# Four edits to the order of work in a fused two-layer transformer kernel: first norm, first maxima, expert sums, first turn

### Which function is being tuned?

```python
x = x + attention_A(ln(x))   # 16 heads of 64, low-rank keys and values: latent = h @ w_kv_down
x = x + block_B(ln(x))       # block_B: norm, causal attention (16 heads of 8, rotary), residual, norm, top-2 of 8 experts
x = x + attention_C(ln(x))   # causal attention, 16 heads of 8, output bias
x = x + ffn_D(ln(x))         # silu gate, hidden 384

# the experts inside block_B; capacity is 512 rows for each
gates = softmax(flat @ Wgate);  _, top_inds = top_k(gates, 2)
mask = zeros((N, E), bool).at[arange(N)[:, None], top_inds].set(True)
pos = cumsum(mask.astype(int32), axis=0) * mask - 1
keep = (pos < capacity) & mask
exp_in = zeros((E, capacity, d)).at[e_flat, p_eff].set(flat[t_flat], mode='drop')
exp_out = gelu(exp_in @ W1 + b1) @ W2 + b2
moe = zeros((N, d)).at[t_flat].add(exp_out[e_flat, p_g] * gate[:, None])
```

### What does the change do?

Four things are reordered. (1) DVE no longer waits for the constant tables before the first norm; the fill of VH with ones moves ahead of the tables' loads. (2) In A0, 16 maxima steps are put between the 18 last projections, after six queries. (3) In all three first sets of maxima, turn0 comes after 11 maxima (max10) and no longer after 15. (4) The gathers of batch 0 have a semaphore for each tile, and their sums and norm statistics are taken tile by tile; the sums of batches 2 and 3 move from before C0's first maxima into steps 13 and 23 of the third attention's first two batches. Besides, the running count of earlier tiles in the routing is made by small PE products in place of a serial row of DVE additions, and three routing steps of B2 come later. `small_phases`, `Steps` counts, buffers and semaphores follow suit.

```diff
+FIRST_QUERIES = 2 * ((AHEAD - 1) // PAIR_TILES + 1)
+
+
+def first_order():
+
+    names = ["hT", "lat"] + [f"q{h}" for h in range(FIRST_QUERIES)]
+    later = [f"q{h}" for h in range(FIRST_QUERIES, HEADS)] + [f"v{k}" for k in range(2 * TILES)]
+    for k, name in enumerate(FIRST_MAXIMA):
+        names.append(name)
+        names += later[k * len(later) // len(FIRST_MAXIMA):(k + 1) * len(later) // len(FIRST_MAXIMA)]
+    return names
+
+
 def first_operands():
 
-    return ["hT", "lat"] + [f"q{h}" for h in range(HEADS)] + [f"v{k}" for k in range(2 * TILES)]
+    return [name for name in first_order()[2:] if name[0] in "qv"]
...
-FIRST_MAXIMA = [f"max{m}" for m in range(AHEAD)] + ["turn0"]
+FIRST_TURN = GROUP_TILES + 1
+FIRST_MAXIMA = [f"max{m}" for m in range(FIRST_TURN)] + ["turn0"] + [f"max{m}" for m in range(FIRST_TURN, AHEAD)]
...
-    16, 17, 18, 20, 21, 22, 25, 26)
-
-HOME_STEP = 28
-WEIGHT_STEP = 26
+    16, 17, 18, 20, 21, 22, 25, 28)
+
+HOME_STEP = 31
+COMBINE_STEPS = (13, 23)
+WEIGHT_STEP = 29
...
-            nc.gpsimd.memset(before[:, 0, :], 0.0).then_inc(setup, 1)
-            pool.wait_ge(setup, 4)
+            nc.gpsimd.memset(VH[:, :, :, HD_A:2 * HD_A].bitcast(F32), 1.0).then_inc(ones_filled, 1)
+            pool.wait_ge(setup, 3)
...
+                ).then_inc(gathered[b] if b > 0 else first_gathered[i], 16)
 
             inverse_root(A0, 0, 0)
-            nc.gpsimd.memset(VH[:, :, :, HD_A:2 * HD_A].bitcast(F32), 1.0).then_inc(ones_filled, 1)
...
-            def first_maxima(s, passes, before=None):
-
-                for m in range(AHEAD):
-                    if before is not None:
+            def first_maxima(s, passes, before):
+
+                for name in FIRST_MAXIMA:
+                    if name == "turn0":
+                        turn_max(s, 0, name, 1)
+                    else:
+                        m = int(name[3:])
                         before(m)
-                    max_scores(s, 0, f"max{m}", m, passes)
-                turn_max(s, 0, "turn0", 1)
+                        max_scores(s, 0, name, m, passes)
 
                 s.work.wait_copied(pe, 0, "turn0")
 
...
-            for name in first_operands()[2:]:
-                if name == "v0":
+            for name in first_order()[2:]:
+                if name == "max0":
+                    copied(A0, 0, [f"q{h}" for h in range(FIRST_QUERIES)])
                     A0.work.wait_copied(pe, 0, "lat")
-                (query if name[0] == "q" else value)(A0, 0, int(name[1:]))
+                    pe.wait_ge(loaded_tables, 16 * TABLES)
+                    pe.wait_ge(setup, 3)
+                if name == "turn0":
+                    turn_max(A0, 0, name, 1)
+                elif name[0] == "m":
+                    max_scores(A0, 0, name, int(name[3:]), next_passes)
+                else:
+                    (query if name[0] == "q" else value)(A0, 0, int(name[1:]))
             operands_ready(A0, 0)
-            pe.wait_ge(loaded_tables, 16 * TABLES)
-            pe.wait_ge(setup, 4)
-            first_maxima(A0, passes)
+            A0.work.wait_copied(pe, 0, "turn0")
...
-            def count(s, tiles):
-
-                pe.wait_ge(s.masks.sem, s.masks.at(0, 1))
+            def count(s, tiles, start):
+
                 s.work.wait_free(pe, 0, "count")
                 bank = work[s.work.bank("count")][:, 0:tiles * EXPERTS]
-                pe.matmul(bank, trib[:, :], maskb16[:, 0:tiles, :].rearrange("p i e -> p (i e)"), start=True, stop=False)
-                pe.matmul(bank, onesb[:, :], before16[:, 0:tiles, :].rearrange("p i e -> p (i e)"), start=False, stop=True
-                          ).then_inc(s.work.ready.sem, 1)
+                each = bank.rearrange("p (i e) -> p i e", e=EXPERTS)
+                for j in range(start):
+                    pe.matmul(each, onesb[:, :], maskb16[:, j:j + 1, :].to_broadcast([P, tiles, EXPERTS]), start=j == 0, stop=False)
+
+                pe.wait_ge(s.masks.sem, s.masks.at(0, 1))
+                pe.matmul(each, trib[:, :], maskb16[:, start:start + tiles, :], start=start == 0, stop=False)
+                for d in range(1, tiles):
+                    last = pe.matmul(each[:, d:tiles, :], onesb[:, :], maskb16[:, start:start + tiles - d, :], start=False,
+                                     stop=d == tiles - 1)
+                last.then_inc(s.work.ready.sem, 1)
...
+            def first_maximum(s, step, name):
+
+                if name == "turn0":
+                    turned(s, 0, name, 0)
+                else:
+                    row_maxima(s, 0, name, int(name[3:]))
+                if name == f"max{GROUP_TILES - 1}":
+                    split_maxima(s, 0, step, 0, "max")
+
             def first_maxima(s, step):
-                for m in range(AHEAD):
-                    row_maxima(s, 0, f"max{m}", m)
-                split_maxima(s, 0, step, 0, "max")
-                turned(s, 0, "turn0", 0)
+                for name in FIRST_MAXIMA:
+                    first_maximum(s, step, name)
...
-            dve.wait_ge(setup, 4)
-            dve.wait_ge(loaded_tables, 16 * TABLES)
...
-            for name in first_operands()[2:]:
-                (query_low if name[0] == "q" else value_low)(A0, 0, lows, int(name[1:]))
+            for name in first_order()[2:]:
+                if name == "max0":
+
+                    dve.wait_ge(setup, 3)
+                    dve.wait_ge(loaded_tables, 16 * TABLES)
+                if name[0] in "mt":
+                    first_maximum(A0, step, name)
+                else:
+                    (query_low if name[0] == "q" else value_low)(A0, 0, lows, int(name[1:]))
             latent_low(A0, 0, lows)
-            first_maxima(A0, step)
...
-            def earlier_tiles(s, step, tiles):
-
-                step(v.tensor_tensor(maskf[:, 0:tiles, :], chosen[:, 0, 0:tiles, :], chosen[:, 1, 0:tiles, :], ALU.add))
-                v.tensor_copy(maskb16[:, 0:tiles, :], maskf[:, 0:tiles, :])
-                for i in range(tiles):
-                    step(v.tensor_tensor(before[:, i + 1, :], before[:, i, :], maskf[:, i, :], ALU.add))
-                step(v.tensor_copy(before16[:, 0:tiles, :], before[:, 0:tiles, :]))
-                v.tensor_copy(before[:, 0, :], before[:, tiles, :]).then_inc(s.masks.sem, 1)
+            def both_choices(s, tiles, start):
+
+                v.tensor_tensor(maskb16[:, start:start + tiles, :], chosen[:, 0, 0:tiles, :], chosen[:, 1, 0:tiles, :], ALU.add
+                                ).then_inc(s.masks.sem, 1)
...
+            def weighed(b, c, i):
+                t = b * TILES + i
+                return v.scalar_tensor_tensor(X[:, t, :], G[:, b, c, i, :], weight[:, c, t:t + 1], X[:, t, :], ALU.mult, ALU.add)
+
+            def combine_choice(step, b, c):
+
+                dve.wait_ge(gathered[b], 16 * CHOICES * TILES)
+                for i in range(TILES):
+                    last = weighed(b, c, i)
+                step(last)
+
             def combine(step, b):
-
-                dve.wait_ge(gathered[b], 16 * CHOICES * TILES)
                 for c in range(CHOICES):
-                    for i in range(TILES):
-                        t = b * TILES + i
-                        last = v.scalar_tensor_tensor(X[:, t, :], G[:, b, c, i, :], weight[:, c, t:t + 1], X[:, t, :],
-                                                      ALU.mult, ALU.add)
-                    step(last)
+                    combine_choice(step, b, c)
+
+            def combine_first(step):
+
+                for i in range(TILES):
+                    dve.wait_ge(first_gathered[i], 16 * CHOICES)
+                    for c in range(CHOICES):
+                        step(weighed(0, c, i))
+                    last = v.bn_stats(stats[:, i, :], X[:, i, :])
+                step(last)
...
-            combine(step, 0)
+            combine_first(step)
             c_step = Steps(C0, 0)
-            layernorm(C0, 0, c_step, 0, X[:, 0:TILES, :], H).then_inc(C0.normed.sem, 1)
+            spread_from_stats(C0, 0, c_step)
+            normalised(C0, 0, 0, X[:, 0:TILES, :], H).then_inc(C0.normed.sem, 1)
             for w in range(2):
                 plain(C0, 0, c_step, w, 0)
                 plain(C0, 0, c_step, w, 1)
-            for b in range(1, B):
-                combine(step, b)
+            combine(step, 1)
             step.end()
             first_maxima(C0, c_step)
             c_step.end()
...
                 def own(n):
                     if b > 0:
                         old_output(s, C1[b - 1], n, tiles_of(X, b - 1), step)
+                    for c in range(CHOICES):
+                        if b + 2 < B and n == COMBINE_STEPS[c]:
+                            combine_choice(step, b + 2, c)
```

More of the change, by code:

```diff
@@ L38 @@
 CONSTS, TABLES = 3, 5
-FIRST_STEPS, LAST_STEPS = 51, 42
+FIRST_STEPS, LAST_STEPS = 37, 39
 ROUTED = (B - 1) * TILES
@@ L471, in program @@
         lsum = sb("lsum", [P, ROUTED])
```

(31 more changed lines are left out.)

### Where does the old version spend its time?

How to read it: one execution, slowest core, us unless ns; L and a number is a source line. 1 busy time by engine, 2 the same in 40 slices (tenths; PEclk the granted TensorE clock), 3 DMA queues, 4 the chain that set the end, 5 groups by cost and what they waited for, 6 DMA issues and landing times.

```text
span 1201.9 us, 20143 instructions
## 1 busy us (share of the span) xinstructions
PE 971.8 (81%) x6268; PEld 642.4 (53%) x6300; DVE 892.8 (74%) x2282; ACT 585.6 (49%) x1036; POOL 529.9 (44%) x904
## 2 busy tenths in 40 slices
PE   5799989998999898867878788545942488898887
PEld 3377767776777676643434445224941245354434
DVE  3879978997799779968898988841214588898933
ACT  3367746774777465703545354513610145454642
POOL 2078728872887288902232332117226123232320
PEclk9799999999999999968898987666975589999999
DMA  5000000000000000560303130004314221313100
GB/s 143 1 1 2 1 1 1 0 0 1 0 0 0 18 1 14 116 164 14 100 15 102 28 105 28 0 10 49 66 44 115 52 74 41 89 40 88 35 9 26
DMA packets 60662, 47.97 MB, mean 40 GB/s; under 512 B 14332, under 2 KB 56992, under 8 KB 60576
## 3 DMA queue, kind: packets, MB, share of 16 engines
q1 hardware_dynamic: 57888, 42.40, 13.2%
q0 software_dynamic: 2688, 4.54, 2.5%
HBM read 33.70 MB, written 12.58 MB: 39 GB/s over the span
## 4 chain that ended last, share of the span: by engine, by line
PE 49%; DVE 33%; issue 10%; POOL 3%; ACT 2%; DMA 1%; another core or an unknown queue 0%; DVEq 0%; ACTq 0%; POOLq 0%
PE scores L927 8%; DVE MX L1680 8%; PE work L889 7%; PE values L949 7%; PE work L898 6%; PE values L963 4%; PE scores L923 3%; PE work L1074 3%; DVE sums L1727 3%; PE values L1273 2%; POOL G L836 2%; DVE QS L1704 2%; PE scores L928 2%; DVE MX L1676 2%; DVE yT L1723 2%
## 5 line engine op out<-in xcount | busy, mean ns | idle before, releaser
L1421 ACT ACTIVATE PS<-scores 128x512 f32<-128x512 f32 x320 | 187.1, 598 | 188.2 <-PE scores L923 185.5
L801 POOL TENSOR_SCALAR_AFFINE_SELECT PS<-PS 128x256 f32<-128x256 f32 (+1 forms) x320 | 121.5, 383 | 329.2 <-ACT PS L1421 327.1
L793 POOL TENSOR_TENSOR PL<-full,PH 128x512 fp32r<-128x512 f32 x160 | 205.7, 1286 | 29.9 <-POOL full L781 29.5
L1680 DVE TENSOR_REDUCE MX<-work 128x1 f32<-128x512 f32 (+2 forms) x384 | 177.0, 504 | 35.9 <-PE work L900 34.9
L898 PE MATMUL work<-KS,QS 72*128 72x512 bf16 (+3 forms) x512 | 151.8, 338 | 57.7 <-DVE MX L1680 24.5
L1396 ACT ACTIVATE full<-scores 128x512 f32<-128x512 f32 x160 | 95.5, 597 | 123.6 <-PE scores L928 67.3
L923 PE MATMUL scores<-QS,KS 108*128 108x384 bf16 (+3 forms) x512 | 134.7, 328 | 20.8 <-DVE QS L1704 15.7
L1672 DVE CUSTOM_DVE_ANT_0 work<-work,causal 128x128 f32<-128x128 f32 (+3 forms) x256 | 119.3, 502 | 28.2 <-PE work L898 26.3
L781 POOL TENSOR_SCALAR_AFFINE_SELECT PH<-PH 128x256 fp32r<-128x256 f32 (+1 forms) x160 | 60.7, 380 | 141.8 <-ACT PH L1397 141.1
L1727 DVE RECIPROCAL sums<-sums 128x128 f32<-128x128 f32 x128 | 120.5, 941 | 0.0
L898 PEld LDWEIGHTS work<-KS,QS 72*128 72x128 bf16 x512 | 54.1, 106 | 100.6 <-DVE MX L1680 30.9
(11 more groups left out here) (208 smaller groups left out, 2045.2 us busy)
## 6 DMA issues: line engine op xcount, KB each, us to landing
QS<-q_pieces SPq DMA_DIRECT2D x96, 96.0 KB
KS<-k_pieces SPq DMA_DIRECT2D x96, 96.0 KB
k_pieces<-piece SPq DMA_DIRECT2D x40, 128.0 KB, 2.4
q_pieces<-piece SPq DMA_DIRECT2D x24, 128.0 KB, 2.4
W<-in_w SPq DMA_DIRECT2D x1, 2048.0 KB, 8.4
exp_out<-sums SPq DMA_DIRECT2D x8, 256.0 KB, 2.3
rows_home<-yT SPq DMA_DIRECT2D x4, 256.0 KB, 2.3
out<-X SPq DMA_DIRECT2D x4, 256.0 KB, 2.3
```

The lines of the kernel that those rows point to most:

```text
L793: nc.gpsimd.tensor_tensor(PL[:, n % P_RING, :], full[:, n % FULL_RING, :], PH[:, n % P_RING, :].bitcast(F32), ALU.subtract).then_inc(s.low ...
L801: nc.gpsimd.affine_select(blocks, blocks, [[0, blocks.shape[1]], [1, P]], ALU.is_ge, nought, base=0, channel_multiplier=-1).then_inc(s.cau ...
L1421: nc.scalar.activation(PS[:, n % PS_RING, :], st[n % ST_BANKS][:, :], ACT.Exp, scale=HD_S ** -0.5).then_inc(s.probs.sem, 1)
L1680: last = v.tensor_reduce(MX[:, g % 2, i, h % GROUP:h % GROUP + 1], src[:, c:c + w], AX_X, ALU.max, negate=True)
```

### How long did it take before?

| what | value |
|---|---|
| median of 3 executions | 1206.19 us (1205.05 to 1207.98) |
| profiled execution: its own time, and its span | 1203.65 us, 1201.9 us |
| busy share PE / PEld / DVE / ACT / POOL | 81% / 53% / 74% / 49% / 44% |
| chain that ended last | PE 49%, DVE 33%, issue 10%, POOL 3%, ACT 2% |
| 0 to 60 us: PE, DVE busy; granted clock | 39.4, 36.1 us; 0.90 |
| 880 to 960 us: PE, DVE busy; granted clock | 24.5, 32.9 us; 0.57 |
| 1010 to 1130 us: PE, DVE busy; granted clock | 102.9, 107.5 us; 0.96 |

### What happened to the run time?

The kernel now needs 2.4% less time.

The changed kernel took 1178.05 us (median of 4, 1176.29 to 1182.34) against 1207.09 us (median of 4, 1205.05 to 1209.71) before: a ratio of 0.9764, 95% interval 0.973 to 0.9798. It is faster, by 28 to 29 us.

What follows compares the result with a forecast made beforehand. Where the change acts, an engine chain or a DMA was taken to set the end, with no attention hiding the work. Savings 8.5 + 6 + 14.5 - 4 + 2 = 27 us; 1206.2 - 27 = 1179 us, between 1172 and 1189.

Steps and rivals of the forecast that it cites:

- first stage: Up to the first attention's scores: earlier norm and projections mixed with maxima save 8.5 us together.
- early turn: Before B0 and C0: turning after max10 lets four maxima run under PE, 3 us at each place, 6 us together.
- routing: Routing without its serial additions: 1 us after the last routing softmax and perhaps 1 us inside B2, 2 us in the sum.
- the early norm gives about 2.5 us: Start of the first stage: transposes wait 3.20 us for H; the folding ends some 2.7 us earlier, so about 2.5 us saved.
- Mixing projections and maxima before the first attention: Before the first attention: PE's 28 us and DVE's 29 us overlap, against 37 in series; 6 of 8 us taken.
- The gap before the third attention: Experts to third attention: with batch 1's sums alone ahead, stacks limit; first maximum at about 928, 14.5 us saved.
- perhaps 1 us inside B2: Inside B2: the routing without its serial additions perhaps saves 1 us.
- the forecast of 1 us: After the last routing softmax: the routing without its serial additions saves 1 us.
- 4 us lost: Third attention: the moved sums, twice 2.31 us, return where DVE is busy 90%, costing 4 us.
- The rival named in the prediction: Moved sums and later weight steps delay attentions, stacks land later, gap before C0 stays: near 1210 us; chance of slower 0.01.

### Why was the prediction right, and which of its terms were not?

The forecast was 1179 us (1172 to 1189), with 27 us saved; measured were 1178.05 us and 28 to 29 us. The direction, the mechanism and the largest term held. That the total came within 1 us is in part luck: terms sized too high (first stage, early turn) and one sized too low (routing) nearly cancelled, and the prediction had no term for TensorE's clock, which moved single stages by several us.

The main cause is the gap between the experts and the third attention. Before the change VectorE took its first maximum at 942.62 us, after an 8.24 us wait for the last of 32 gathers, though TensorE had been released by the operand stacks at 929.40. The gathers end late because GpSimd issues one each 1.25 us (0.94 us and a pause of 0.30); the last was issued at 934.48 us. With only batch 1's sums ahead, the first maximum follows the stacks by 0.8 us. The stretch from the inverse root of the norm to the next batch's norm fell from 54.1 to 40.1 us. With the sums of batches 2 and 3 put back ahead of it, it was 51.4 us, and the kernel's ratio to the one before rose from 0.9764 to 0.9859. So that move alone gives 11.3 us there, the largest single part, and costs 3.0 to 3.3 us in the attention: some 8 us net. The tile-by-tile sums of batch 0 stand ahead of it, where the stretch from the first gather to the inverse root fell by 2.2 us, from 15.5 us to 13.3 in all seven profiled runs that have them.

Point by point:

- The step "the early norm gives about 2.5 us" failed. It took the wait for H for the only one. The transposes came 1.8 us earlier. With the norm waiting for the tables again and the rest unchanged they started at 17.52 us, against 16.64; with the filling of VH put back behind the norm they started at 17.48. So each of the two is worth some 0.9 us in these profiles, and 0.3 to 0.9 against the start in other runs with the same instructions there. The filling was read as a detail. Ahead of the norm it does not slow VectorE's four operations on H (1.11 us in place of 4.09); ahead of the tables' loads it puts their issue 3 us later, and the load of Wo is then issued at 8.62 us and not at 11.03. That load is most likely what holds the transposes once the norm is early: in the six profiled runs with the early norm it landed at 16.5 to 17.4 us, and each time the transposes followed within 0.15 us. No run moved that load by itself.
- Mixing projections and maxima before the first attention was sized at 6 us. With all projections first again, the stretch from the transposes to the first score took 40.90 us in place of 36.99: 3.9 us, or 2.7 against the slowest of the profiled runs with mixing. The missing part most likely lies in pauses, which no run removed: TensorE stands 1.67 us before the first maxima, because the first six queries must all be copied, and 2.51 us before the scores for the low part of the latents, which VectorE computes last. What the prediction did not have at all: unmixed, TensorE idles beside the maxima, and its granted clock was 0.56 from 46.24 to 59.80 us in the kernel before; mixed, it was 1.00 from 27.00 us to the first score.
- The early turn, the first transposition of maxima after 11 of them and not after 15, was sized at 3 us at each of two places. Turning after 15 maxima again cost 2.5 us before the second attention and 1.6 before the third: 4.1 for 6. Of the 2.5, 1.3 us are the earlier start of the small values (10.29 us after the first maximum, not 11.58), and 1.2 us are the same products at a granted clock of 0.94 in place of 0.84; two other runs with the early turn had 0.85 and gained 1.6 us only. Why less came than forecast was not tested.
- The gap before the third attention was sized at 14.5 us, and 3 of the 6 us of the early turn were to fall there as well. Together 17.5 were forecast and 16.1 measured. From the first gather to the first maximum the gap shrank by 14.1 us, so its own term was right; from the first maximum to the next norm it shrank by 2.0 us, where the early turn was to give 3.
- The routing without serial additions was sized at 2 us and measured 3.3 + 1.6 = 4.9 us, between the first attention's last output and the first gather. In all profiled runs with the new routing this took 339.8 to 343.0 us, against 346.8 before. Inside B2 VectorE was freed of a row of casts and additions that took 3.2 us, in an attention that it limits; "perhaps 1 us inside B2" undersized that. After the last routing softmax, the forecast of 1 us held: from VectorE's sum of the two choices to its use of the count it took 1.8 us before (804.91 to 806.75) and 0.55 now, 0.36 of it waiting. This group was not undone in a run, so the shares of its parts (fewer additions, the three later steps) stay open.

```profile
790.50 0.19 DVE L2040 TENSOR_TENSOR maskb<-sums 128x32 bf16<-128x32 f32 x1
791.05 0.22 DVE L2050 TENSOR_TENSOR sums<-sums,work 128x64 f32<-128x64 f32 x1 [0.36 <-PE work L1266]
```

- "4 us lost" to the moved sums was right in kind: at equal granted clock the two batches that hold them took 52.16 and 54.26 us, and 50.55 and 52.53 with the sums left out, so 3.3 us for operations that last 5.1. But the third attention became 7.6 us longer in the profiled run. What remains is the granted clock: its last two batches, unchanged in work, took 54.33 and 46.61 us at 0.87 and 0.93, against 51.18 and 44.35 at 0.97 and 1.00 before. In a run with only the filling moved back, hence with the same instructions there, they took 51.17 and 44.38 us at 0.97 and 1.00. The drop is thus no fixed price of the sums. Whether the sums make it likelier is open: in three profiled runs without them there the last two batches had clocks of 0.94 to 0.97 and 1.00; of five with them, two had 0.97 and 1.00, and three 0.87 to 0.90 and 0.93 to 0.96.

The rival named in the prediction, a gap that stays because the stacks land later beside the gathers, did not come: from the norm's inverse root to the stacks' release took 25.1 us before (904.34 to 929.40) and 25.5 us after (886.14 to 911.64).

### What carries over to other kernels?

When an engine waits for the last of many transfers, ask which of them its next work needs; the others' use can move into a stage that hides it, and can cost there up to its own length if that engine is the limit (here 3.0 to 3.3 us for 5.1 us of operations). A wait removed is worth only the distance to the next one: list all that the instruction waits for, also transfers, before pricing it. And an instruction moved ahead of a row of loads reorders those loads against the ones that matter.

### What did the runs show of the hardware?

The length of a stage follows the granted clock, and where it drops differs between runs of the same instructions. The third attention took 207.4, 207.6, 209.6, 204.5 and 201.6 us in five profiled runs with identical instructions there. Over the four executions of the changed kernel, mean clocks of 0.911, 0.908, 0.903 and 0.900 went with spans of 1174.6, 1175.4, 1177.3 and 1180.6 us. In the kernel before, TensorE ran dry at about 885 us, and the clock was 0.50 from 888 to 908; it was 0.50 as well from 942 to 962, where TensorE was busy for 7 of 10 us, and 1.00 from 1042 to 1082 us, where it was busy for 8 to 10 of 10. These are the two levels, 1.2 and 2.4 GHz; windows between them mix both. The Trainium skill, page "TensorE: Matmul & The Clock Gate", section "Part 1: The HAM clock gate", says the same of the levels (only half or full rate) and that the number of slow matmuls varies from run to run of one kernel. These traces agree: the first twelve query products took 5.84 to 7.14 us in six profiled runs with the same instructions there. A difference of a few us in a total is therefore not proof of a change's worth; the stretch that it touches, at equal clock, is.

VectorE's first norm slowed down beside GpSimd's filling of VH: four operations on H took 4.09 us in all before, of which the longest 3.52 us, while the filling ran for 3.50 us from 14.04; with the filling out of the way they took 1.11 us. With the filling put back they took 4.09 us beside it again:

```profile
7.61 3.50 POOL L853 MEMSET VH<- 128x4096 f32 x1
7.67 4.09 DVE L1678 TENSOR_SCALAR H<-X,mv,rstd 128x128 f32<-128x128 f32 x4 [1.17 <-POOL rstd L785]
```

The Trainium skill, page "SBUF — State Buffer", section "Who interferes with whom", describes this as an exclusive lock: whichever of the two issues first holds a shared pair of ports for its whole instruction, against VectorE operations of such kinds as this one (TENSOR_SCALAR, in modes that use both ports). The trace agrees: of the four operations above, two are recorded with 3.52 and 3.32 us and end within 0.15 us of the filling's end, and the other two take 0.33 to 0.34 us, about as all four do (0.34 to 0.35 us) without the filling beside them.
